# One product for values and router logits per token tile in the shared-expert stage, and three pairs of banks for queries and scores

## The diff under test

The values are no longer computed in attention. In the first stage each tile gets one product of `xT` (stationary) with a joint matrix of 274 columns: Wv's 256 and the router's 18. ScalarE copies the result from PSUM to a ring of three buffers, GpSimd copies the logits out and makes the high and low part, and a DMA stores both parts to `vals` in memory; attention loads them per batch (`vals_load`) into `vv`. The products of logits in 128 columns and their transposes are gone, and so are the copies of values in attention. The stores of `keys` become steps of their own. Queries and scores now take turns on three pairs of banks, `qT` is two buffers by group, the first group has its queries made before attention starts, group 0's successor is made inside group 0, the queries of the last group are made in group 6 and not in 5, the last pair of scores of group 0 is copied in two halves as the last group's was, and the first `weigh` of group 1 comes after its third pair of scores.

```diff
-RLO = 32
+VRC = D + RC
+VR = 3
+RINGS = 3
...
     beside = {
-        0: ([("router_split",), ("root", 1), ("stats", 2)], [("weights_hi", 3), ("invert", 1)], []),
-        1: ([("norm", 1), ("weights_lo", 3)], [("logits", 0)], []),
+        0: ([("root", 1), ("stats", 2)], [("weights_hi", 3), ("invert", 1)], []),
+        1: ([("norm", 1), ("weights_lo", 3)], [("value_split",)], [("keys_store", 0)]),
         2: ([], [("tokens_in", 1)], [("weights_lo", 4), ("weights_hi", 4), ("stats", 3)]),
-        3: ([], [], [("stats", 4)]),
+        3: ([], vals(0, 0, 1, 2), [("stats", 4), ("keys_store", 1)]),
         4: ([("weights_lo", 5)],
-            [("logits", 1), ("logits_turn", 0), ("weights_hi", 5), ("root", 2, 3), ("invert", 2, 3)],
+            [*vals(0, 3), *vals(1, 0, 1), ("weights_hi", 5), ("root", 2, 3), ("invert", 2, 3)],
             []),
-        5: ([("logits_turn", 1), ("best_experts", 0)], [], []),
-        6: ([("expert_load", 0)], [], []),
+        5: ([], vals(1, 2, 3), []),
+        6: ([("expert_load", 0), ("best_experts", 0)], [], []),
         7: ([("norm", 2), ("stats", 5)], [("stats", 6), ("norm", 3), ("expert_split", 0)], []),
         8: ([("tokens_in", 2)], [], []),
-        9: ([], [("tokens_in", 3), ("stats", 7)], []),
-        10: ([], [("logits", 2)], []),
-        11: ([("expert_load", 1), ("root", 4, 5, 6, 7), ("logits", 3), ("invert", 4, 5, 6, 7)],
-            [("logits_turn", 2)],
+        9: ([], [("tokens_in", 3), ("stats", 7)], [("keys_store", 2)]),
+        10: ([], vals(2, 0, 1), [("keys_store", 3)]),
+        11: ([("expert_load", 1), ("root", 4, 5, 6, 7), ("invert", 4, 5, 6, 7)],
+            vals(2, 2, 3),
             []),
-        12: ([("norm", 4)], [], [("logits_turn", 3)]),
-        13: ([], [("tokens_in", 4)], [("norm", 5), ("expert_split", 1)]),
-        14: ([], [("logits", 4)], []),
-        15: ([("norm", 6)], [("tokens_in", 5)], [("expert_split", 2)]),
-        16: ([], [("tokens_in", 6), ("norm", 7)], []),
-        17: ([("logits", 5)], [("logits_turn", 4), ("best_experts", 1)], []),
-        18: ([("tokens_in", 7)], [("expert_split", 3)], []),
-        19: ([("logits_turn", 5), ("logits", 6)], [], [("best_experts", 2)]),
-        20: ([], [("logits_turn", 6), ("logits", 7)], [("expert_split", 4)]),
-        21: ([], [("logits_turn", 7)], [("best_experts", 3)]),
+        12: ([("norm", 4)], vals(3, 0, 1), []),
+        13: ([], [*vals(3, 2, 3), ("tokens_in", 4)], [("norm", 5), ("expert_split", 1)]),
+        14: ([], vals(4, 0, 1), [("keys_store", 4)]),
+        15: ([("norm", 6)], [*vals(4, 2, 3), ("tokens_in", 5)], [("expert_split", 2)]),
+        16: ([], [*vals(5, 0, 1), ("tokens_in", 6), ("norm", 7)], [("keys_store", 5)]),
+        17: ([], [*vals(5, 2, 3), ("best_experts", 1)], [("keys_store", 6)]),
+        18: (vals(6, 0, 1), [("tokens_in", 7), ("expert_split", 3)], []),
+        19: ([], vals(6, 2, 3), [("best_experts", 2), ("keys_store", 7)]),
+        20: ([], vals(7, 0, 1), [("expert_split", 4)]),
+        21: ([], vals(7, 2, 3), [("best_experts", 3)]),
...
-        if b == PAIRS:
-            steps.append(("heads", 0, 0))
+        if b in (PAIRS - 1, PAIRS):
+            steps.append(("heads", 0, b - PAIRS + 1))
         if 0 < b <= PAIRS:
             steps.append(("blk_hidden", b - 1))
+        if b == PAIRS:
+            steps.append(("heads_split", 0, 0))
         if b == PAIRS + 1:
-            steps.append(("values_first", 0, 0))
+            steps.append(("heads_second", 0, 1))
...
-    ahead = {1: split("heads", 1, 1), 2: split("heads", 2, 0), 3: split("heads", 2, 1), 4: split("heads", 3, 0),
-             5: split("heads", 3, 1), 6: split("values", 3, 1)}
-    behind = {2: split("values", 1, 1), 3: split("values", 2, 0), 4: split("values", 2, 1), 5: split("values", 3, 0)}
+    ahead = {g: split("heads", *divmod(g + 2, 2)) for g in range(1, GROUPS - 3)}
+    ahead[GROUPS - 2] = split("heads", *divmod(GROUPS - 1, 2))
...
-    steps += [("keys_load", 1), ("shift_in", 0), ("shift_in", 1), ("heads_second", 0, 0), ("heads_split", 0, 0), ("ones",), *split("values", 0, 0)]
+    steps += [("shift_in", 0), ("keys_load", 1), ("vals_load", 0), ("shift_in", 1), ("vals_load", 1),
+              ("heads_split", 0, 1), ("ones",)]
...
-            steps += [*(weigh(old) if g else []), *scores(g, 2), ("scores_max", g, 2), *(rows(new + 1) if g == 0 else [])]
+            steps += [*(weigh(old) if g > 1 else []), *scores(g, 2), ("scores_max", g, 2), *(weigh(old) if g == 1 else []),
+                      *([("rows_in", new + 1)] if g == 0 else [])]
...
         if g in (1, 3):
             steps.append(("keys_load", g // 2 + 2))
+        if g in (3, 5):
+            steps.append(("vals_load", g // 2 + 1))
         if g == 0:
-            steps += [*split("heads", 0, 1), ("heads", 1, 0), ("tops", g), ("heads_split", 1, 0),
-                      ("values", 0, 1), *spread(g), ("values", 1, 0), ("less", new),
-                      ("values_split", 0, 1), ("less", new + 1), *spread_second(g), ("probs", new), ("values_split", 1, 0),
-                      ("less", new + 2), ("probs_hi", new), ("probs", new + 1), ("probs_hi", new + 1), ("probs_lo", new),
-                      ("less", new + 3), ("probs_lo", new + 1), *rows(new + 2), *rows(new + 3)]
+            steps += [("tops", g), *later_gather(new), *later_gather(new + 1), ("heads", 1, 0), *spread(g), ("less", new),
+                      ("probs", new), ("less", new + 1), ("heads_split", 1, 0), *spread_second(g), ("probs_hi", new),
+                      ("probs", new + 1), ("probs_lo", new), ("less", new + 2), ("probs_hi", new + 1), ("less", new + 3),
+                      ("probs_lo", new + 1), *rows(new + 2), *rows(new + 3)]
...
+def early_vals(c, n):
+
+    return c < 2 and n < 2
...
-            elif kind in ("logits", "logits_turn", "counts", "rows_map"):
+            elif kind == "vals" and early_vals(*step[1:]):
+                banks = [(("down", step[2]), step)]
+            elif kind in ("vals", "counts", "rows_map"):
                 banks = [(("turn", turn % 2), step)]
                 turn += 1
             elif kind in ("blk_turn", "mix"):
@@ -329,8 +348,8 @@
                 banks = [(("turn", 0), step)]
             elif kind == "down":
                 banks = [(("down", step[2]), step)]
-            elif kind in ("heads", "values", "scores"):
-                banks = [(("ring", ring % 2), step)]
+            elif kind in ("heads", "scores"):
+                banks = [(("ring", ring % RINGS), step)]
...
-        qT = at("qT", r_ew, [P, 2, KD, NT], F32R)
+        qT = [at(f"qT{n}", where, [P, 2, KD, CHUNK], F32R) for n, where in enumerate((r_xr, r_ew))]
         vv = at("vv", r_ew + 4 * PART, [P, 2, 2, BT, VC], F32R)
         r_pT = r_ew + 4 * PART + 4 * 2 * 2 * BT * VC
         pT = [*(at(f"pT{n}", r_pT + n * PART, [P, 2, NT], F32R) for n in range(CT - 1)),
-              at(f"pT{CT - 1}", r_xr, [P, 2, NT], F32R)]
+              at(f"pT{CT - 1}", r_ew + PART, [P, 2, NT], F32R)]
...
-        LAST_PAIR = (GROUPS - 1, CT - 1)
+        HALVED = ((0, CT - 1), (GROUPS - 1, CT - 1))
...
+                elif kind == "vals":
+                    t = CT * a[0] + a[1]
+                    e.wait_ge(vals_lo, t + 1)
+                    e.dma_start(vals[t // BT, :, :, t % BT, :], vals_out[:, t % VR, :, :].bitcast(F32)).then_inc(
+                        vals_stored[t % VR], 16)
+                elif kind == "keys_store":
...
+                elif kind == "vals_load":
+                    b, r = a[0], a[0] % 2
+                    if b == 0:
+                        e.wait_ge(blk_downed, USED)
+                        for n, s in enumerate(vals_stored):
+                            e.wait_ge(s, vals_stored_upto(n, TILES))
+                    elif b >= 2:
+                        e.wait_ge(weighed, BT * (b - 1))
+                    for part in (HI, LO):
+                        e.dma_start(vv[:, r, part, :, 0:D].bitcast(F32), vals[b, :, part, :, :]).then_inc(vals_loaded[r], 16)
...
+                elif kind == "vals":
+                    t, r = CT * a[0] + a[1], (CT * a[0] + a[1]) % VR
+                    e.wait_ge(vals_copied, t + 1)
+                    if t >= VR:
+                        e.wait_ge(vals_stored[r], 16 * (t // VR))
+                    e.tensor_copy(logits_sb[:, t, :], vals_f[:, r, D:VRC]).then_inc(logits_copied, 1)
+                    e.tensor_copy(vals_out[:, r, HI, :], vals_f[:, r, 0:D]).then_inc(vals_hi, 1)
+                    e.wait_ge(vals_hi, t + 1)
+                    e.tensor_tensor(vals_out[:, r, LO, :], vals_f[:, r, 0:D], vals_out[:, r, HI, :].bitcast(F32),
+                                    ALU.subtract).then_inc(vals_lo, 1)
...
-                elif kind == "logits":
-                    c = a[0]
-                    if c == 0:
-                        e.wait_ge(router_lo, 1)
-                    e.wait_ge(xT_lo, KD * (c + 1))
```

(149 more changed lines are left out.)

108 lines of the change are left out of this document (57 added, 51 removed).

## The program it belongs to

```python
xn = layernorm(x)
# attention, per batch of 1024 tokens
q = xn @ Wq.T + bq;  k = xn @ Wk.T + bk;  v = xn @ Wv.T + bv
z = softmax(q @ k.T / 16) @ v
# experts: 16 of hidden size 128, the best 2 per token, and one shared expert of hidden size 512
gates = softmax(xn @ Wg.T)
scores, inds = top_k(gates, 2);  scores = scores / sum(scores)
y_e = (silu(xn @ We_gate[e].T) * (xn @ We_up[e].T)) @ We_down[e].T
y = sum of scores * y_e over the two experts of each token
shared = (silu(xn @ Ws_gate.T) * (xn @ Ws_up.T)) @ Ws_down.T
y = y + sigmoid(xn @ Wsg.T) * shared
out = x + z + y
```

## Baseline

| | us |
|---|---|
| median of 3 runs | 511.03 (510.03 to 512.67) |
| profiled execution | 510.55 |
| its span in the trace | 508.7 |

### Its profile

The page is one execution under the profiler, slowest core; times in us unless marked ns, Lnnn a source line. Parts: engine busy times, 40 slices in busy tenths (PEclk is TensorE's granted clock), DMA queues, the critical chain, the costliest instruction groups (busy, mean ns, idle before and its releaser), DMA issues.

```text
span 508.7 us, 9935 instructions
## 1 busy us (share of the span) xinstructions
PE 503.5 (99%) x3411; PEld 462.0 (91%) x3411; DVE 402.8 (79%) x847; ACT 279.6 (55%) x466; POOL 201.2 (40%) x178
## 2 busy tenths in 40 slices
PE   8999999999999999999999999999999999999997
PEld 7898988888889999999999889999989898989897
DVE  5989457899997677677776288997969797887997
ACT  4777784346655465555555547473826454553652
POOL 0001021111005777777770370454363437262740
PEclk9999999999999999999999999999999999999999
DMA  8927176111123555786586740632243212121212
GB/s 305 416 113 278 80 292 250 41 57 33 62 63 105 182 188 182 232 300 200 184 155 137 253 140 21 201 109 63 84 153 127 84 61 74 43 77 48 82 54 74
DMA packets 31184, 71.27 MB, mean 140 GB/s; under 512 B 5312, under 2 KB 9792, under 8 KB 30112
## 3 DMA queue, kind: packets, MB, share of 16 engines
q1 hardware_dynamic: 23840, 51.80, 28.1%
q0 software_dynamic: 6864, 18.75, 14.3%
q10 hardware_dynamic: 432, 0.09, 0.1%
HBM read 43.34 MB, written 27.28 MB: 139 GB/s over the span
## 4 chain that ended last, share of the span: by engine, by line
PE 70%; POOL 14%; DVE 7%; issue 6%; DMA 2%; ACT 0%; DVEq 0%
PE ps L808 54%; POOL blk_x L765 14%; PE ps L948 7%; PE ps L814 2%; DMA blk_x<-rows,row 2%; PE ps L903 1%; PE ps L861 1%; PE ps L1018 1%; PE ps L965 1%; DVE pT L1334 1%; PE ps L912 1%; DVE place_hot L1523 1%; DVE sil L1412 1%; PE ps L1050 1%; DVE hT L1334 1%
## 5 line engine op out<-in xcount | busy, mean ns | idle before, releaser
L795 POOL DMA_INDIRECT rows_y<-ytab,slot x64 | 82.5, 1289 | 87.2 <-DVE acc L1690 67.5
L765 POOL DMA_INDIRECT blk_x<-rows,row x79 | 86.1, 1090 | 47.2 <-issue 23.2
L808 PEld LDWEIGHTS ps<-vv,pT 128*128 128x128 f32 x768 | 94.6, 189 | 1.3 <-DVE pT L1334 0.3
L808 PE MATMUL ps<-vv,pT 128*128 128x258 f32 x768 | 95.6, 283 | 0.1
L808 PE MATMUL ps<-xT,shared_w 128*128 128x512 f32 x384 | 92.6, 394 | 0.4 <-DVE sil L1412 0.2
L808 PEld LDWEIGHTS ps<-xT,shared_w 128*128 128x128 f32 x384 | 70.7, 188 | 15.5 <-issue 0.8
L808 PE MATMUL ps<-qT,xbT_hi 128*128 128x512 f32 x256 | 79.1, 390 | 0.0
L1018 PE MATMUL ps<-expert_w,blk_xT 128*128 x474 | 66.0, 288 | 0.4 <-DVE blk_xT L1334 0.4
L1018 PEld LDWEIGHTS ps<-expert_w,blk_xT 128*128 128x128 f32 x474 | 59.0, 190 | 0.6 <-issue 0.6
L1322 ACT ACTIVATE probs_f<-probs_f 128x1024 f32<-128x1024 f32 x32 | 33.8, 1057 | 41.3 <-DVE probs_f L1675 41.2
L1128 ACT ACTIVATE scored_t<-ps 128x1024 f32<-128x1024 f32 (+1 forms) x33 | 32.4, 996 | 43.6 <-PE ps L808 39.4
(11 more groups left out here) (167 smaller groups left out, 858.9 us busy)
## 6 DMA issues: line engine op xcount, KB each, us to landing
ytab<-blk_y SPq DMA_DIRECT2D x40, 256.0 KB, 2.9
keys<-xT SPq DMA_DIRECT2D x8, 1024.0 KB, 6.1
stage_e<-in_experts SPq DMA_DIRECT2D x16, 384.0 KB, 3.1
rows<-xn SPq DMA_DIRECT2D x8, 512.0 KB, 3.1
xbT_hi<-keys SPq DMA_DIRECT2D x8, 512.0 KB, 6.0
xbT_lo<-keys SPq DMA_DIRECT2D x8, 512.0 KB, 7.1
out<-acc SPq DMA_DIRECT2D x32, 128.0 KB, 1.8
acc<-in_x SPq DMA_DIRECT2D x7, 512.0 KB, 8.8
```

The lines of the kernel that those rows point to most:

```text
L765: e.indirect_dma_start(out=blk_x[:, q, n, :], out_offset=None, in_=rows, in_offset=bass.IndirectOffsetOnAxis(ap=row[:, 2 * b + n:2 * b + n ...
L795: e.indirect_dma_start(out=rows_y[:, r, k, :], out_offset=None, in_=ytab, in_offset=bass.IndirectOffsetOnAxis(ap=slot[:, k, i:i + 1], axis=0),
L808: ins = e.matmul(dst, stationary(p, k), moving(q, k), start=(n == 0), stop=(n == total - 1))
```

## Measured

New time over old: 1.0155, so slower.

The changed kernel takes 518.41 us (517.00 to 520.71) beside 510.31 us before: 1.0155 times as long, with a 95% interval of 1.0133 to 1.0177. It is 8.1 us slower; 504 us was forecast. (510.31 us is the median of 8 runs of the kernel before, 511.03 us that of its first three.) Its profiled execution took 518.81 us, its span is 516.8 us.

The account below looks back on a forecast made before the run. TensorE was taken as the bound: from 511.03 us, 10.1 us of logits products and transposes go and 1.5 us of wider products come, giving 502.4 us. With 1.5 us given back for waits: 504 us, between 500 and 509.5 us.

Parts of the forecast that it names:

- That TensorE is the bound and time goes by the sum of its matmuls: Attention: TensorE busy through all 40 us of a stretch, VectorE next at 35.00; net on TensorE -8.6 us.
- 10.1 us of logits products and transposes gone: Removed from TensorE: 32 logits matmuls and 32 transposes over 8 chunks, 0.91 and 0.35 us per chunk.
- 1.5 us for 18 more columns: Added on TensorE in the first stage: 192 products, each 18 columns wider, 1.5 us in all.
- the prediction's slope: TensorE's matmul time per added column: 0.42 ns, from 0.12 us at 256 columns to 0.228 us at 512.
- 8.6 us forecast: Net fall of TensorE's time over the kernel, from 511.03 to 502.4 us.
- 1.5 us was given back: Allowance for short TensorE waits in attention, first-stage copies and opening loads, added to reach 504 us.
- That the first stage's copies would not hold up TensorE as long as two banks turn over: First stage: TensorE doesn't wait for ScalarE's and GpSimd's copies if banks turn over in time; within the 1.5 us allowance.
- That the opening of attention would give back little, with the third pair of banks to hide it: Attention: three score pairs run ahead of VectorE's chain, hiding most TensorE waits; within the 1.5 us allowance.
- the 2.9 us per group that values leave behind: Attention: each group loses 24 value matmuls, 2.9 us; VectorE's idle time goes from 3.4 to about 1.7 us.
- That 6 MB of loads at the opening must land in time: Opening of attention: about 6 MB of keys and values must land before the first weighted sum; within the 1.5 us.
- The strongest way to the other side: VectorE and late value loads bound attention, GpSimd's splits stall the first stage: about 514 us; slower by over 0.5%: 0.06.
- The range: Whole kernel: 500 to 509.5 us around 504 us; faster by over 0.5% 0.83, within 0.5% 0.11.

Follow-up runs that it names:

- the profile in which TensorE's waits at the opening were 2.4, 0.9 and 0.3 us: The changed kernel with an early GpSimd subtraction, later loads of values and group 2's queries split ahead of the first exponential: 509.36 us, ratio 0.9977.

## Review

### Why the prediction was wrong

**Main cause.** The change made the kernel 8.1 us slower (518.41 beside 510.31 us) because of two holes on TensorE; without them it is 3.0 us faster. The first hole comes from GpSimd: its first subtraction of the program began 6.7 us late with nothing in the profile to wait for, and ScalarE, and behind it TensorE, stood at that. The second comes from VectorE's order: at the opening of attention it stood 4.5 and 1.2 us at gathered expert rows ahead of work that TensorE needed. With one GpSimd subtraction issued early and nothing else altered the time was 512.72 us, 5.7 us less. With the first two additions of gathered expert rows moved behind the first group's maxima and nothing else altered it was 512.55 us, 5.9 us less. With both, and the split of group 2's queries ahead of the first exponential, it was 507.27 us, 11.1 us less, and under the kernel before. Either hole turns the gain into a loss of about 2 us; both together make the 8.1 us.

**That TensorE is the bound and time goes by the sum of its matmuls.** Right about the work, and wrong as a forecast of the time. The work was counted well: 10.1 us of logits products and transposes gone, 1.5 us for 18 more columns (0.128 us a product measured, as by the prediction's slope). TensorE's busy time fell by 4.0 us in the changed kernel, in which matmuls at half clock count longer, and by 6.8 us (503.5 to 496.7 us) with the holes mended, beside 8.6 us forecast; the busy time is taken from modelled ends, and the rest of that difference isn't explained. The sum leaves out every moment in which an engine has nothing to run, and those rose from 5.2 to 17.3 us. With both holes mended the kernel is still 3.3 us above the forecast of 504 us: TensorE's busy time is 1.8 us short of the 8.6 us, and it idles 8.3 us, 3.1 us more than before where 1.5 us was given back. Those 3.1 us are spread, about 1 us each over the first stage, the experts and the opening of attention.

**That the first stage's copies would not hold up TensorE as long as two banks turn over.** The prediction let ScalarE and GpSimd copy the values beside TensorE for a share of the 1.5 us that it gave back. This step failed, and it cost 5.7 us. The banks do turn over at GpSimd's steady 1.3 us a tile (copies of 0.20 and 0.40 us and a subtraction of 0.73 us). But GpSimd's first subtraction began 6.73 us after the instruction ahead of it, with no wait in the profile. With three buffers ScalarE stood at the fourth tile for 5.0 us, and in its order the weights that TensorE needed next came behind it: TensorE idled 2.2 us and then had 3.4 us at half clock. In the kernel before, GpSimd's subtractions follow long idle times (106.8 us ahead of seven of them), where such a wait would cost nothing. One row of the trace before did show a wait of the kind, ahead of another instruction, GpSimd's one early all-reduce (a reduction over the partitions). Of the groups of GpSimd's instructions in the first 200 us (busy, mean ns | idle before):

```profile
L777 POOL PARTITION_ALL_REDUCE spread_zero<-zero x1 | 0.6, 606 | 6.6 <-issue 6.6
```

The Trainium skill, page "GPSIMD Engine Reference", section 2.1 "Instruction dispatch", says that the first call to a freshly loaded kernel of GpSimd's cores pays about 6 us with no instruction visible in a profile. The traces agree in look and roughly in size: 6.7 us here, 8.2 us where the subtraction was issued as one of the first instructions, and 6.0 to 7.3 us ahead of the all-reduce in all the kernels; no run shows what the engine does in that time.

**That the opening of attention would give back little, with the third pair of banks to hide it.** The prediction put 1.5 us to this and the first stage together. This step failed too, by the larger hole: 7.0 us idle and 6.8 us at half clock around its end. The prediction priced the 2.9 us per group that values leave behind as a share of VectorE's load. It missed that the values and queries were also the cover of two latencies. Before, 3.3 us of matmuls stood between the experts' last product (283.0 us) and the first scores (286.3 us), and 11.2 us (297.3 to 308.5 us) between group 0's last scores and group 1's first. After, attention's scores begin right at the end of the experts (307.65 us), and 2.7 us of queries stand behind group 0. From the first gather to the first addition it is 7.5 us in both. But the gathers of expert rows can start only when the experts' results are stored: 0.9 us after the first scores before, 5.0 us after them now (287.19 and 312.62 us). VectorE, which reads its list in order, stood at them between two maxima. The third pair of banks did not help, as one of the three held group 2's queries, whose split stood behind the first exponential; the change had put it there, and with it alone back ahead of the exponential the kernel took 515.49 us, 2.9 us less. That the order is what costs is shown by the run that moved only the additions (5.9 us); that the shortened cover brought the wait about is read from the two traces and wasn't tried by itself.

**That 6 MB of loads at the opening must land in time.** Named as a risk, and a small one. With the loads of values held back until the scores were done the time fell by 1.1 us only, VectorE's wait for the rows from 4.5 to 3.8 us. With them at the opening and the order mended, TensorE idled 0.15 of 20 us beside DMA engines that were 78% busy.

**The strongest way to the other side**, VectorE 93% busy as the bound of attention, to 514 us. The side was right and the mechanism mostly wrong. From 360 to 480 us TensorE was busy in 120 of 120 us at full clock, with VectorE at 88%; nothing was paid back there. The stall of the first stage that it named did come, but by one late start and not by the rate of GpSimd's splits. Its sum doesn't come out either: eight groups that give back 2.9 less 1.2 us are 13.6 us, which is 516 us from 502.4 us with no load or stall added. The loss lay in two single places that an average of busy shares doesn't show.

**The range**, 500 to 509.5 us, was built around 1.5 us of give-back. Every term in it was a rate; neither of the two single events, which cost 11.1 us together, had a term, and being slower by over 0.5% had a chance of 0.06.

### What to carry to other kernels

When work moves off an engine that is the bound, list what it covered: for each latency that it stood in front of (a store and a gather, a reduction, a bank), compare the matmuls left there with the time of the wait, and look at what each in-order engine will stand at. An addition that isn't urgent belongs behind the chain that is. When an engine gets a new kind of instruction early in a stage that others wait on, issue one of its kind at the start, on any small tile.

### What the runs showed of the hardware

GpSimd's first TENSOR_TENSOR stood idle for 6.7 us with nothing to wait for (8.2 us at the start of the program with the early subtraction), and after it a 128x256 subtraction follows its copy at once and takes 0.6 to 0.7 us. A TENSOR_TENSOR of one column (0.18 us) at the start was enough: the 6.7 us did not come back for the 128x256 form. It didn't remove the wait of another kind of instruction: the first all-reduce still stood 6.0 us in that run.

TensorE's granted clock fell to its lower level (0.5 of full, 1.2 of 2.4 GHz) for 3.4 us soon after 2.2 us of idle time, and for 6.8 us around the end of the 7.0 us of idle time. At the lower level three matmuls of 512 columns took 1.28 us from start to start (334.97 to 336.25 us) where they take 0.68 us at full clock (324.53 to 325.21 us). In the profile in which TensorE's waits at the opening were 2.4, 0.9 and 0.3 us it stayed full.
